# Turning two of ten blocks of the softmax matrix with the DMA queue instead of TensorE

## The edit

P's last two blocks (8 and 9) are no longer turned by TensorE. Right after the exponentials ScalarE writes their high part from SBUF, VectorE their low part after the low part of the queries, and SyncE's queue turns both parts in one DMA transpose. TensorE turns eight blocks: 6 and 7, then 0 to 3, then 4 and 5.

```diff
-                PT_BLOCKS = ((8, NJ), (0, 4), (4, 8))
+                PQ = 8
+                PT_BLOCKS = ((6, PQ), (0, 4), (4, 6))
...
+                        def turn_p(n):
+
+                            s = n % 2
+                            sp.wait_ge(ph_lo, n + 1)
+                            if n >= 2:
+                                sp.wait_ge(pv_prod, n - 1)
+                            sp.dma_start_transpose(ptq[:, s].rearrange("p a k n -> p (a k) n"),
+                                                   ph[:, s].rearrange("p a n -> p (a n)")).then_inc(p_turned[s], 16)
+
                         for i in range(NP):
                             if i:
+                                turn_p(2 * i - 1)
                                 turn_o(2 * i - 2)
...
+                            turn_p(2 * i)
+                            if i:
                                 turn_o(2 * i - 1)
...
+                                if j == PQ:
+                                    pe.wait_ge(p_turned[s], 16 * pair + 16)
...
-                                                  pt[:, s, a, P * j:P * (j + 1)],
+                                                  pt[:, s, a, P * j:P * (j + 1)] if j < PQ else ptq[:, s, a, j - PQ, :],
...
+                        def ph_high(n, s, pair, known):
+                            act.wait_ge(expd, n + 1)
+                            if known >= 2:
+                                act.wait_ge(p_turned[s], 16 * pair)
+                            a.mul(ph[:, s, 0], pr[:, s, PQ * P:NJ * P], P_SCALE).then_inc(ph_hi, 1)
...
                             exp(n, s)
+                            ph_high(n, s, i, known)
                             q_high(i + 1, s, 1 - par, Q)
...
+                        def ph_low(n, s):
+                            dve.wait_ge(ph_hi, n + 1)
+                            v.scalar_tensor_tensor(ph[:, s, 1], pr[:, s, PQ * P:NJ * P], P_SCALE, ph[:, s, 0],
+                                                   ALU.mult, ALU.subtract).then_inc(ph_lo, 1)
...
                             if known >= 1:
                                 p_low(n - 1, 1 - s)
                             q_low(i + 1, s, 1 - par, Q)
+                            ph_low(n, s)
                             if stats:
                                 stats(i + 1, s)
```

More of the change, by code:

```diff
@@ L583, in build @@
                 mxs = sb(run, "mxs", [P, 2, NH])
-                pt = sb(run, "pt", [P, 2, 2, NJ * P], f16)
+                pt = sb(run, "pt", [P, 2, 2, 8 * P], f16)
+                ph = sb(run, "ph", [P, 2, 2, 2 * P], f16)
+                ptq = sb(run, "ptq", [P, 2, 2, 2, P], f16)
                 rc = sb(run, "rc", [P, 2, NH])
@@ L619, in build @@
                     "wo_hi", "wo_lo", "abs_done", "abs_sums_added", "gamma_product", "threshold_seq", "thresholds_made", "w_compared", "w_done", "pr_zeroed"))
+                ph_hi, ph_lo = sem("a_p_halves_hi"), sem("a_p_halves_lo")
+                p_turned = [sem("a_p_turned0"), sem("a_p_turned1")]
                 oh_hi, oh_lo = sem("a_o_halves_hi"), sem("a_o_halves_lo")
@@ L685, in _ @@
                                 load_sum(2 * i + 2)
+                        turn_p(2 * NP - 1)
                     @block.gpsimd
@@ L779, in transpose_p, with weigh_v @@
                                 last.then_inc(pt_prod, 1)
-                        def weigh_v(n, s):
+                        def weigh_v(n, s, pair):
                             first = [True, True]
@@ L860, in half @@
                             if known >= 1:
-                                weigh_v(n - 1, 1 - s)
+                                weigh_v(n - 1, 1 - s, pair=i - 1 + s)
                         def last_half(s):
@@ L868, in last_half @@
                             project_o(n - 3, 1 - s, pair=NP - 3 + s)
-                            weigh_v(n - 1, 1 - s)
+                            weigh_v(n - 1, 1 - s, pair=NP - 2 + s)
                         pe.wait_ge(pr_zero, 1)
@@ L888, in _ @@
                         first_up(0)
-                        weigh_v(NL, 1)
+                        weigh_v(NL, 1, pair=NP - 1)
                         project_o(NL - 1, 0, products=(0,))
@@ L949, in last_half @@
                             exp(n, s)
+                            ph_high(n, s, NP - 1, n)
                             if s == 0:
```

## The program it belongs to

```python
x = x + jnp.tanh(g_xattn[0]) * _L0_xattn_ref(_layernorm(x), ctx_1024, w_q, w_k, w_v, w_o)
x = x + jnp.tanh(g_ffn[0]) * _L0_ffn_ref(_layernorm(x), W_fc, ln_w, ln_b, W_proj)

def _L0_xattn_ref(query, kv_source, w_q, w_k, w_v, w_o):
    q = (query @ w_q.T).reshape(B, T_q, 16, 32)
    k = (kv_source @ w_k.T).reshape(B, 77, 16, 32)
    v = (kv_source @ w_v.T).reshape(B, 77, 16, 32)
    attn = softmax(einsum('bqhd,bkhd->bhqk', q, k) * 32 ** -0.5)
    return einsum('bhqk,bkhd->bqhd', attn, v).reshape(B, T_q, 512) @ w_o.T
```

## The kernel as it stood

| | |
|---|---|
| median of 3 runs | 782.92 us (782.47 to 784.73) |
| the profiled execution: its own time / its span | 786.15 us / 784.3 us |
| busy share, whole span | PE 97%, DVE 82%, ACT 60%, POOL 33% |
| 180 to 220 us: busy PE, DVE, ACT, POOL of 40 us | 39.78, 35.98, 26.65, 27.17 us |
| DMA share, 180 to 220 us | 0.51 |
| in that window: DVE line 1008 after line 1006 | starts 209.31 us, takes 0.69 us |
| subtracting the maxima of the scores ends | 212.38 + 0.47 us |

### Its profile

One profiled execution on the slowest core, in us unless ns is written; L12 is line 12 of the kernel. 1 busy time (PEld: TensorE's weight loads), 2 busy tenths in 40 slices (PEclk: granted clock), 3 DMA queues, 4 the chain that ended last, 5 costly groups with the idle time before them and its releaser, 6 DMA issues.

```text
span 784.3 us, 15120 instructions
## 1 busy us (share of the span) xinstructions
PE 758.1 (97%) x5706; PEld 438.5 (56%) x5706; DVE 646.0 (82%) x1132; ACT 470.4 (60%) x756; POOL 261.3 (33%) x256
## 2 busy tenths in 40 slices
PE   4887999999999999999999999999999999999997
PEld 4575777777777777544444444444444444444443
DVE  7687788889889888679779789699699698876866
ACT  2377886666766666365376466466556554663752
POOL 2343468658666685404004003021030040301200
PEclk9869999999999999999999999999999999999999
DMA  9168775675554442101102102103002003011011
GB/s 312 54 174 243 212 180 122 150 152 143 120 120 109 89 101 56 28 1 21 34 0 55 54 1 75 34 0 81 27 20 80 7 22 85 0 54 54 1 40 68
DMA packets 112496, 62.33 MB, mean 79 GB/s; under 512 B 97600, under 2 KB 98112, under 8 KB 112448
## 3 DMA queue, kind: packets, MB, share of 16 engines
q1 hardware_dynamic: 112448, 61.69, 30.8%
HBM read 29.69 MB, written 8.39 MB: 49 GB/s over the span
## 4 chain that ended last, share of the span: by engine, by line
PE 57%; DVE 0%; issue 0%
PE psum L1241 28%; PE psum L1230 28%; PE psum L1263 0%; PE psum L1255 0%; DVE t L1391 0%; DVE t L1415 0%; PE psum L1270 0%; PE psum L1271 0%; DVE gr L1395 0%
## 5 line engine op out<-in xcount | busy, mean ns | idle before, releaser
L1241 PE MATMUL psum<-wt,gw 128*128 128x512 f16 x1024 | 236.7, 379 | 0.0
L1309 ACT ACTIVATE gf<-psum 128x512 f32<-128x512 f32 x128 | 75.6, 591 | 180.3 <-PE psum L1230 175.3
L1241 PEld LDWEIGHTS psum<-wt,gw 128*128 128x128 f16 x1024 | 99.5, 98 | 119.5 <-issue 0.8
L1353 DVE SCALAR_TENSOR_TENSOR gw<-gf,wsc,gw 128x512 f16<-128x512 f32 x128 | 103.3, 807 | 50.8 <-ACT gw L1315 50.7
L1230 PE MATMUL psum<-g_xt_odd,wt 128*128 128x512 f16 x512 | 117.7, 379 | 0.0
L1230 PE MATMUL psum<-g_xt,wt 128*128 128x512 f16 x496 | 114.2, 379 | 0.0
L1315 ACT ACTIVATE gw<-gf,wsc 128x512 f16<-128x512 f32 x128 | 92.6, 723 | 4.4
L818 PE MATMUL psum<-wo,ot 128*128 128x512 f16 x384 | 88.3, 379 | 0.0
L1214 POOL TENSOR_TENSOR grs<-ge,neg_half 128x4 f32<-128x4 f32 x8 | 8.1, 1018 | 234.9 <-DVE ge L1387 234.9
L1230 PEld LDWEIGHTS psum<-g_xt_odd,wt 128*128 128x128 f16 x512 | 50.1, 98 | 60.4
L1361 DVE TENSOR_TENSOR s<-s,gf 128x512 f32<-128x512 f32 x112 | 83.2, 743 | 0.0
(11 more groups left out here) (162 smaller groups left out, 1122.7 us busy)
## 6 DMA issues: line engine op xcount, KB each, us to landing
xs<-x SPq DMA_DIRECT2D x16, 512.0 KB, 4.8
wt<-w_ffn SPq DMA_DIRECT2D x8, 1024.0 KB, 5.9
wc<-w_ffn SPq DMA_DIRECT2D x16, 512.0 KB, 4.7
out<-ob SPq DMA_DIRECT2D x28, 256.0 KB, 2.1
wt<-wk_t SPq DMA_DIRECT2D x1, 1024.0 KB, 6.1
wt<-wq_t SPq DMA_DIRECT2D x1, 1024.0 KB, 8.4
wt<-wv_t SPq DMA_DIRECT2D x1, 1024.0 KB, 11.3
wt<-wo_t SPq DMA_DIRECT2D x1, 1024.0 KB, 13.4
```

Of the source, the lines that this page charges most:

```text
L1241: last = mm(R[tt][:, :], gw[:, a, h, tt * P:(tt + 1) * P], wpr[:, h, :], start=(h == 0 and a == 0), stop=(h == HB - 1 and a == 1))
L1309: a_.activation(gf[:, h % GR], Z[h % NZ][:, :], ACT.Gelu, scale=1.0 / X_SCALE).then_inc(gelu_done, 1)
L1353: v.scalar_tensor_tensor(gw[:, 1, h, :], gf[:, h % GR], wsc[:, h:h + 1], gw[:, 0, h, :], ALU.mult, ALU.subtract).then_inc(gw_ready, 1)
```

## Measured

The kernel now needs 1.1% more time.

The changed kernel takes 792.99 us (median of 4 runs, 790.72 to 793.56), the kernel before 782.92 us: ratio 1.0114, 95% interval 1.0096 to 1.0132. It is slower, by 10 us by the medians and 9 us by the ratio.

A forecast was written before the change was run, and what follows sets the result against it. TensorE bounds the attention loop, together with VectorE in halves with a weight chunk. Losses of 8.4 + 1.6 us less 3.6 gained make 6.4 us, lowered a little: 788.0 us, between 780.5 and 792.5.

The forecast's parts named there:

- TensorE saves 0.23 us a half: Attention loop: two fewer turned blocks give back 0.23 us wherever TensorE alone sets the pace, at most 7.5 us.
- In every half with a chunk VectorE has no slack: Attention loop, halves making a weight chunk ternary: normalisation starts without idle time, so any VectorE delay stalls TensorE in full.
- VectorE is delayed twice: Halves with a chunk: ScalarE's copy before the queries adds about 0.35 us, VectorE's own about 0.4; together 0.7 us.
- Twelve halves lose 0.7 us and four 0.4 us: Attention loop: twelve chunk halves closing statistics lose 0.7 us each, four with a chunk alone about 0.4 us.
- the 6.4 us that were worked out: Attention loop: losses of 8.4 and 1.6 us less 3.6 us gained in the other 15 or 16 halves.
- The transpose was charged nothing: Added DMA transpose of P: about 7 us to land where those of o take 3.2 us, so no cost.
- The strongest way to the other side: Most chunk halves have slack, delays hide, two thirds of TensorE's gain survives: about 778 us; chance of faster 0.20.

The follow-up runs named there:

- the first four experiments: Changed kernel with, one at a time: DMA transposes left out (788.56 us), copies left out (783.16), VectorE's copy ahead of queries' low part (798.41), ScalarE's behind high part (790.08).

## Review

### Why the prediction was right about the direction and short on the size

The main cause of the outcome: the two added copies (ScalarE's high part and VectorE's low part of P's last two blocks) lengthen VectorE's chain in the halves (steps of one tile) of the attention loop that also make a weight chunk ternary, from 8.55 to 9.25 us in the typical one, and TensorE has to wait for VectorE's normalised tile there. With the copies left out and all else of the change kept, the kernel took 783.16 us against 792.99, the same as before (783.06). In the profiled executions the loop from tile 5 to tile 28 is 5.6 us longer, the copies' cost less what TensorE gained. The rest, some 4 us of the medians' 10, was lost ahead of it, at the loop's start: with the added DMA transposes left out, the kernel took 788.56 us and the loop stayed as long. The trace shows one late transpose there, and a lower clock after it. How the 4 us divide is not shown, as the traces of the kernels with these transposes differ there by up to 2.6 us.

Point by point:

- TensorE saves 0.23 us a half by turning eight blocks instead of ten. Right where TensorE alone sets the pace: 1.17 became 0.94 us, and halves without a chunk went from 8.55 to 8.32 us.
- In every half with a chunk VectorE has no slack, and any delay stalls TensorE. Right for the eleven that also close the layer-norm statistics: 9.25 against 8.55 us in the typical one, and TensorE stands 0.71 us ahead of the second group of blocks. With the copies left out such a half took 8.47 us, so the slack was 0.08 us. Not so for the other five: in the kernel before, VectorE waited 0.39 us for TensorE in three of them and 0.99 and 0.57 us in the last two.
- VectorE is delayed twice, by ScalarE's copy through the queries' high part and by its own copy, 0.35 + 0.4 less a little = 0.7 us. The sum held nearly: the parts were 0.45 and 0.33 us, together 0.78, and less the slack of 0.08 that is the 0.70 us measured. ScalarE's copy costs 0.33 us to the start of the next instruction and 0.12 us more, as it starts only at the end of the exponentials: the queries' high part started 1.23 us after the exponentials' start before (212.89 to 214.12 us) and starts 1.68 us after it now.
- Twelve halves lose 0.7 us and four 0.4 us. Too simple, and there are eleven and five: one lost 1.18 us, its copy stretched to 0.89 us beside a GpSimd addition; six lost 0.70; four lost only 0.3, since in the kernel before their ternary step started 0.43 us behind GpSimd's weight comparison and took 1.76 us, while now it starts 1.2 us or more behind it and takes 1.25; three with a chunk alone lost 0.37, which is 0.78 less their slack of 0.39; and the last two gained 0.22. The sum over these halves was +7.1 us, against 10.0 predicted, and seven halves without a chunk gave back 1.6. The loop lost 5.6 us, near the 6.4 us that were worked out and the 5.1 us that were forecast.
- The transpose was charged nothing, as 7 us are left for it and those of o land in 3.2. This step failed. It held in the steady loop: with the transposes left out each half stayed as it was within 0.1 us. It failed at the first tile, whose transpose is issued behind loads of 1.5 MB; TensorE waited 4.54 us for it and then worked for some 5 us at a granted clock of 0.61, which cost about 2.4 us more by the starts of its instructions. With the transposes left out the kernel took 788.56 us, 3.8 us less than the changed kernel by the two ratios and 4.6 by the medians, and the intervals lie apart. With the first transpose moved ahead of the loads it took 789.59 us, 3.0 to 3.7 us less, but there the intervals overlap, and in its trace a turned x came late in place of P. This term is most of what lies between the forecast of 788.0 us and the median of 792.99, half a microsecond past the end of the range; the ratio of 1.0114 puts the time at 791.8 us, inside it.
- The strongest way to the other side, that most chunk halves have slack, did not happen: five of sixteen had it, and only in the last two was it enough to hide the delays.

That the profiled executions differ by 6.7 us and the medians by 10 is the same place: the profiled execution of the kernel before had a wait of 3.04 us for a turned x at the loop's start and took 3.2 us more than its median. That the faster ones lack this wait fits, but is argued, not shown. Their granted clocks fit too: 0.984 over the whole profiled execution, after whose wait the clock fell, and 0.986 to 0.991 in the 15 executions of that kernel beside the first four experiments; 0.982 to 0.987 in the changed kernel's, and 0.985 to 0.991 with the transposes left out.

### What to carry to other kernels

Work taken off a full engine is worth almost nothing in the stages where a second engine ends just as late (here 0.08 of 0.23 us, even without the copies): read, for each kind of step of the loop, which engine arrives last and by how much, and price the new instructions in the steps with no slack. A copy inserted between two links of a chain (exponentials, then queries) costs its whole time, here 0.45 us, wherever the chain has no slack, although its engine is 60% busy. And a DMA in a loop has to be priced at the loop's first pass too, where the queue still carries the loads of the start.

### What the runs showed of the hardware

An instruction of VectorE with both inputs in SBUF was stretched by one of GpSimd. The copy of 128x256 (inputs pr and ph) took 0.42 us alone. When it started 0.66, 0.71 and 0.06 us after GpSimd's addition of 128x512 it took 0.89, 0.84 and 1.49 us, and each time it ended 0.28 us after the addition. With that addition taken away it took 0.42 us, and the kernel that has this copy ahead of the queries' low part went from 798.41 to 787.31 us. VectorE's instructions that read one input from PSUM, such as the queries' low part, kept their 0.69 us beside the same addition.

The Trainium skill (SBUF — State Buffer, section SBUF: two separate sides) says that a VectorE instruction with two SBUF inputs and a GpSimd instruction that reads SBUF take one port pair in turns, and that the one that starts later is blocked until the other is through. The trace of the addition agrees, to the 0.28 us. Beside GpSimd's weight comparison it does not agree in full: VectorE's ternary step started 0.43 us after it and ended before it, only 0.5 us longer than alone. Timeline of the kernel before:

```profile
181.28 2.86 POOL L727 TENSOR_SCALAR wb<-wc,thr 128x1024 f16<-128x1024 f32 x1
...
181.71 1.76 DVE L1020 SCALAR_TENSOR_TENSOR wt<-wc,thr,wb 128x1024 f16<-128x1024 f32 x1
```

In the kernel after, the same step started 1.23 us after the comparison and was not longer than alone:

```profile
184.71 3.05 POOL L745 TENSOR_SCALAR wb<-wc,thr 128x1024 f16<-128x1024 f32 x1
...
185.94 1.26 DVE L1053 SCALAR_TENSOR_TENSOR wt<-wc,thr,wb 128x1024 f16<-128x1024 f32 x1
```

With VectorE's copy ahead of the queries' low part, the copy started 0.44 to 0.53 us after the comparison in eleven halves, took 0.86 to 0.96 us, and each time ended 1.38 to 1.40 us after the comparison's start; one that started 0.02 us after it took 0.43. Less the 0.28 us seen beside the addition, that is 1.1 us: an estimate of how long the comparison, 2.86 us in all, held VectorE up, and the step that started at 1.23 us fits it. The measurement decides here, with the reservation that GpSimd's spans in a profile are rough.
